# A new interleaving of the pieces of a two-layer decoder, and its unread products moved

## What was changed

The string `MERGED` is exchanged for another interleaving of the same parts: no track changes, and no engine gets a part more or less. Seventeen of its twenty lines differ, the first twelve nearly throughout, the next five in places. In `IDLE` the unread products move: the digits sum to 125 before and 124 after. Since the banks are handed out along the string, their assignment follows. No other line of the program changes. The diff, cut in the string:

```diff
--- before.py
+++ after.py
@@ -208,33 +208,33 @@
 SIGNS = "ABCDEFGHIJKLMNOPQRSTUVWXYZabcdefghijklmnopqrstuvwxyz0123456789!#$%&()*+,-./:;<=>?@"
 
 IDLE = (
-    "000000600300000200000120030052050320000501400000000000000000000000000000000000000000000000000000000000000000"
+    "000000600022000202000120030042020040010601400000000000000000000000000000000000000000000000000000000000000000"
     "000000000000000000000000000000000000000000000000000000000000000000000000000000000000000000000000000000000000"
-    "000000000000000000000000000000000000000000000000000000000000000000000000000000000000000006510401000210000000"
-    "000000000000000000000000000000000000000000000000000000000000000000000000000000000000928509050000000000000000"
-    "000000000000000000000000000000000000000000000000000000000000000000000000000000000000000000000000000000000020"
-    "142201000000000000000000000000000000000000000000000000000000000000000000000000000920000000000000000000000000"
+    "000000000000000000000000000000000000000000000000000000000000000000000000000000000000000008320201010000000000"
+    "000000000000000000000000000000000000000000030000000000000000000000000000000000000000927509050000000000000000"
+    "000000000000000000000000000000000000000000000000000000000000000000000000000000000000000000000000000000000040"
+    "113102000000000000000000000000000000000000000000000000000000000000000000000000000920000000000000000000000000"
     "0000000000000000000000000"
 )
 
 MERGED = (
-    "334634343C4C5ACCB4AA6(B4%CB6*4AC3B6BC4A46(ABAB6B3)C4CAB3BCA4CAABBB3CC3B4C334A4CBABA6B(BACCABBCACA5BBBA(ACC%B",
-    "BC*A(8C)A!BBA!BA9C!BBAC9ACC89B!BFBGAFCG3CBFC(FGFH(AHABFCGABFBBAHFCGFCBCFHGA%CBF*(BA)HABAB5FCGAFCBCBAAC8HBB3B",
-    "!F4!GA9A!FC96FCBCB839C34!ABABH4FHBAMGACFLGMFCBCBALFCAGHAB(BFBKHFLCGKF(BMFHG3CFC%HA*FBCGA(AB)FB5BAHACFGCFCBB3",
...
-    "FbXVHPaUQb9PTV!PQUHFQxWaxPxHxPVTMZQUPRVxaUxLTWZxQx9PTWPQPR8VxQWx9PxbVxPTTPQU!MFQxRVxaUxGbTPTWxLPPQReFVxgQTFG",
-    "xTxPxPQWhPRKxQFxLHxGTKPMPQPFRQTPHPQFRhGTPFRTFHGFFHGFFHcGFFHGFFHH22M22h2L2M22LJbKLKbaMbKMaXZZndbnxbxxaxxbxaxx",
...
+    "334634343C4C5ACCB4AA6(BB%C4A*46C3BB(64ACA4)ABBB3C4CAB3CBA4CAABBB3CC3B4C334A46CBA6(BAB6BA(CCABBC%C*A(ABB)5BAC",
+    "ACBBCAAC8BB!BA!A9C!BBAC9ACC89!BB(FBGA(FCGACFBCBFHGCAFBBFHGFAHABACFGC3CBFBC3A46HABFB5BGAACFCBFBCGFHC8HBF!G!F9",
+    "!FH9AH3B8M439%4!A*(FB)GALACFGCFCBBAHACFGMABFBCBACBFBCLACFGHFBHBGA(ABACFCBFBCGFHCAA(BAHBBFCGACFBCB3H85K!%LFC*",
...
+    "bUVFXHVP(aUQPTVUbQPWQxHVPTxaUMxPxPVRZQU!TQxWLxP9xxWPTQP8MVxRQxaPxW9xPTV!TPRZQUbTFVxQxUGTxWPxaLPPReQKFgTLxVQx",
+    "FxGxTPbhPQWPRFxQxGHxKTPMPQPFRQTPHPQFRhGTPFRTFHGFFHGFFHcGFFHGFFHHJ2M22h2L2M22L2bKLbKaMbKMaXZZndbxbxxxaxbxxaxn",
...
```

More of the change, by code:

```diff
@@ L220 @@
 MERGED = (
-    "334634343C4C5ACCB4AA6(B4%CB6*4AC3B6BC4A46(ABAB6B3)C4CAB3BCA4CAABBB3CC3B4C334A4CBABA6B(BACCABBCACA5BBBA(ACC%B",
-    "BC*A(8C)A!BBA!BA9C!BBAC9ACC89B!BFBGAFCG3CBFC(FGFH(AHABFCGABFBBAHFCGFCBCFHGA%CBF*(BA)HABAB5FCGAFCBCBAAC8HBB3B",
-    "!F4!GA9A!FC96FCBCB839C34!ABABH4FHBAMGACFLGMFCBCBALFCAGHAB(BFBKHFLCGKF(BMFHG3CFC%HA*FBCGA(AB)FB5BAHACFGCFCBB3",
-    "C84HB3!F4!GAA9B!AB6A9CFCB8CBF9!ACAFHBBHABGMAFLCGFMBC3LCFBCA4KF(BBALG(AHBACFGCFCBBFCGAH3BHABKB5FMAFCGAC%BCF*B",
-    "CA8HBBA(H)3BF!4!G3A94!FC9ACB3CBF4C8GAHFB9FHB!AH6FBMGA(LFGFM(LCFGHKABCFBCLACKAMBFBBAHGKCFMBAFBGAFCNxCxFxxGCxA",
@@ L226 @@
[L226 to L230, removed]
@@ L231 @@
-    "FbXVHPaUQb9PTV!PQUHFQxWaxPxHxPVTMZQUPRVxaUxLTWZxQx9PTWPQPR8VxQWx9PxbVxPTTPQU!MFQxRVxaUxGbTPTWxLPPQReFVxgQTFG",
-    "xTxPxPQWhPRKxQFxLHxGTKPMPQPFRQTPHPQFRhGTPFRTFHGFFHGFFHcGFFHGFFHH22M22h2L2M22LJbKLKbaMbKMaXZZndbnxbxxaxxbxaxx",
-    "aZZNaaZWajkZnjWjkbVj2kWjlV2jjlckUNkj2WWja2kZlajnVZkWjbV2UjYbjkja2lljVnbkUlca2UjVZTjTajlVZkUbk2PVnjQUaTkbPWPQ",
-    "2jXjQxlVTPxkxPbxQP2UnjQxRVjxxUbkxTPTaW2PQPxbQxWaxPxlVZRQPWTPTRVjxxjbTQxUbkPPQl2ZRPdajVbTjQUlaPWPakZQnRZaPcTj",
-    "RajTVkWZljna2ZkjbX2jlajkZlj2aZkbj2jbkjnaljkbjla2jcnjlkZaj2WkZj2bjkj2kleanljgjkj2jkjlh2ljWnkj2VljWkjbV2bkUjWj",
@@ L236 @@
-    "Wkj2VlUlkjYWnhjlV2bjjalkbkj2jVl2kUajUVZjbVjbkhUa2ljVnbjklUa2jWlkVj2UlnVUZadXZrWannZWaZVWajVZbkUVjnaUkjWcZ2kj",
-    "rjV2laWjkqj2jkljqZ2knjpbjkjl2bjkjal2ljnkbjla2jqjkZk2qajnqpjjlkrslZnkj2bjp2jkljla2bjkjle2kgjnjkj2jklhjnl2jkqj",
+    "334634343C4C5ACCB4AA6(BB%C4A*46C3BB(64ACA4)ABBB3C4CAB3CBA4CAABBB3CC3B4C334A46CBA6(BAB6BA(CCABBC%C*A(ABB)5BAC",
+    "ACBBCAAC8BB!BA!A9C!BBAC9ACC89!BB(FBGA(FCGACFBCBFHGCAFBBFHGFAHABACFGC3CBFBC3A46HABFB5BGAACFCBFBCGFHC8HBF!G!F9",
+    "!FH9AH3B8M439%4!A*(FB)GALACFGCFCBBAHACFGMABFBCBACBFBCLACFGHFBHBGA(ABACFCBFBCGFHCAA(BAHBBFCGACFBCB3H85K!%LFC*",
@@ new lines @@
+    "GK!3BA69(FB!4)M9A3BH8F49!AHACFGC3CBFBCGAFBMBA4HF(BAGALCFCBFBCGFHCAAHBABMBACFLCFBCBGACAFHBB(BAGFC3CBCFGHF5A8B",
+    "CAHBFB!G3!K64%A9(*L!)AB9KCFCBC3F4MA8BCA9A!B3BHFBHGAM4FCLFGCBCAFBMGACALFHB(BABAFCGFCBCBAKCALKHBB3MB3F46G53K4F",
+    "MFG3HNxA4xHxFxxCxAxFCBxBCGFC8HBHF!GAN!ABA9(B!AC9FCB8CFB9CAA!B%BHF*BHGNAMFLCGFMBC3LCFGHF(AHABFC)GABFTTBBAHFCG",
+    "FCBCAFHBGCAABF5BB3HP46KQ3(LT34K4(PMAQFxCxGxFCxBCPAHQ8BTCAP!BB!AQ%P9*(B!P)xAQRx9xPxCTPTQCP8QxRF9xB!TAxGCAxPTB",
+    "CPQPRAQxBxATBTBPxCxPQCPFBxRQxxCFxTTHPHPQ(PAxQAxBPxPCQPAQRBARBTBPCTPQ3CBPRAFBRTG(TAMFGCFLCXAHBFB5BAGMAFCLFCBC",
@@ new lines @@
+    "BFGH8CcHBF!GFWF!GFW9FVHG%WF*HV(FH)GUbFUWFYHWKALAVHKBBW!VbVaUM9VMUXLbAXVMaUCVCZLCUb8BWK9L!AVKCBFMBAGUFVbGKFMa",
+    "BUAFWBNxxGxFWxxAxVbxxWaZFdHVCFaCUBAVCABUGANWBFBBHZVGWFWaFGCZAaWBZAVHaNBFWHVZCFbGUHa8WWZFa!V!ZUc9FWYHVFTbTVGU",
+    "bUVFXHVP(aUQPTVUbQPWQxHVPTxaUMxPxPVRZQU!TQxWLxP9xxWPTQP8MVxRQxaPxW9xPTV!TPRZQUbTFVxQxUGTxWPxaLPPReQKFgTLxVQx",
+    "FxGxTPbhPQWPRFxQxGHxKTPMPQPFRQTPHPQFRhGTPFRTFHGFFHGFFHcGFFHGFFHHJ2M22h2L2M22L2bKLbKaMbKMaXZZndbxbxxxaxbxxaxn",
+    "aZZNaaZWjakZnjWjkbVj2kWjlV2jjlckUNkj2WWja2kZlajnVZkWUbjYV2jbjkja2lljVnbkUlca2UjVZTjTajlVZkUbk2PVnjQUaTkbPWPQ",
@@ L238 @@
+    "2jXjQxlVTPxkxPbxQP2UnjQxRVjxxUbkxTPTaW2PQPxlQbjxWaxjxPRVZQWTPTklxPRjxQxjbVTP2bPQUlRPaZQdbTVPaPURaQZWTkPanZjR",
+    "cajTkZlnVj2WaZkjbX2jlajkZlj2aZkbj2jbkjnaljkbjla2jcnjlkZaj2WkZj2bjkj2kleanljgjkj2jkjlh2ljWnkj2VljWkjlV2bbkUjW",
+    "jkWj2jVlWknjhlVb2jjlkUYVj2kUla2UVbjVkUajjhkZlnVj2bjbkU2ajlbjkWlVj2aUlnVUXZadZrWnanZWaVZWajVZbkUVjnaUkjWcZ2kj",
+    "rjV2laWjkqj2jkljlZ2kqnjpbjkj2bjkja2lljnkbjla2jqjkZk2qajnqpjZlkrsljbnpj2kjla2jbkjl2jkjle2kgjnjkj2jklhjnl2jkqj",
     "2jkjq2klpjnlqjksjlnkj2jlp2jqkhjlp2jjlksk2jnjkjl2jknjl2jkjhl2jkjl2kjjkjlnj2kjl2jkjl2jkhjl2kjjkjl2jnkjl2jklj2l",
```

## The program it belongs to

```python
x = ln(x + causal_attention_16_heads(x, W_attn, W_proj))       # norm 0
x = ln(x + sum_e gate_e * (proj_out_e @ relu(proj_in_e @ ctx)))# as called: x is the layer's input,
                                                               # ctx_512 the weights, itok the experts
x = ln(x + moe_top2(x, 8 experts, 128 -> 128 -> 128))          # norm 2, first routed stage
x = ln(x + causal_mean(x))                                     # norm 3
x = ln(x + cross_attention(x, ctx_512))                        # norm 4
x = ln(x + moe_top2_softmax(x, 8 experts, 128 -> 512 -> 128))  # norm 5, second routed stage
```

## Baseline

| | |
|---|---|
| time, median of 3 runs | 778.0 us (777.11 to 781.34) |
| profiled execution, its own time | 781.27 us |
| span of the profiled execution | 779.2 us |
| TensorE matmuls busy | 696.0 us (89%), 6000 records |
| VectorE / ScalarE / GpSimd busy | 533.2 / 477.3 / 400.3 us |
| mean granted TensorE clock | 0.967 |
| chain that ended last | TensorE 70%, VectorE 12%, issue 5%, ScalarE 4%, GpSimd 4%, DMA 3% |

### Profiler output for the unedited kernel

One profiled execution on the slowest core, in us unless ns is written; L12 is line 12 of the kernel. 1 busy time (PEld: TensorE's weight loads), 2 busy tenths in 40 slices (PEclk: granted clock), 3 DMA queues, 4 the chain that ended last, 5 costly groups with the idle time before them and its releaser, 6 DMA issues.

```text
span 779.2 us, 18368 instructions
## 1 busy us (share of the span) xinstructions
PE 696.0 (89%) x6000; PEld 596.4 (77%) x6013; DVE 533.2 (68%) x2063; ACT 477.3 (61%) x1231; POOL 400.3 (51%) x449
## 2 busy tenths in 40 slices
PE   7878999999999999997999998799998898979870
PEld 5557878888888989894778895488997688869770
DVE  5687888888898887899888856557575476113334
ACT  4635475575646667646757742497768766636562
POOL 4824420603347615386471077771277747767760
PEclk9999999999999999999999998799999999999895
DMA  7970000000021216210213636577575567867622
GB/s 233 283 198 1 16 1 16 1 2 14 1 59 53 70 42 167 62 43 17 66 55 83 164 112 223 180 202 204 161 191 176 148 180 211 229 178 199 171 74 84
DMA packets 113387, 89.03 MB, mean 114 GB/s; under 512 B 21776, under 2 KB 96912, under 8 KB 113024
## 3 DMA queue, kind: packets, MB, share of 16 engines
q1 hardware_dynamic: 103936, 69.10, 32.0%
q0 software_dynamic: 8928, 17.38, 7.7%
q10 hardware_dynamic: 432, 1.39, 0.5%
HBM read 60.51 MB, written 27.52 MB: 113 GB/s over the span
## 4 chain that ended last, share of the span: by engine, by line
PE 70%; DVE 12%; issue 5%; ACT 4%; POOL 4%; DMA 3%; DVEq 0%; SPq 0%; ACTq 0%; POOLq 0%
PE mix L1376 14%; PE hid L1401 9%; PE mix L1422 9%; PE hid L1358 4%; PE light L1328 4%; PE hid L1360 4%; PE hid L1359 4%; PE light L1316 3%; PE light L1307 3%; POOL rows_back L761 3%; PE light L1233 2%; PE light L1385 2%; ACT x_all L882 2%; PE light L1256 2%; PE light L1338 2%
## 5 line engine op out<-in xcount | busy, mean ns | idle before, releaser
L746 POOL DMA_INDIRECT rows_sorted<-x_all,slot x128 | 124.1, 970 | 92.4 <-DVE slot L1156 55.0
L761 POOL DMA_INDIRECT rows_back<-rows_done,slot x112 | 107.0, 955 | 70.8 <-issue 40.2
L916 ACT ACTIVATE hidden_s<-hid,early 128x128 f32<-128x128 f32 x340 | 96.7, 370 | 46.6 <-PE hid L1401 46.4
L1376 PE MATMUL mix<-late 128*128 128x128 f32 x1024 | 124.9, 276 | 0.0
L1376 PEld LDWEIGHTS mix<-late 128*128 128x128 f32 x1024 | 120.4, 192 | 3.3 <-issue 1.4
L1108 DVE TENSOR_TENSOR rows_y<-mix,b_out 128x128 f32<-128x128 f32 x170 | 43.2, 288 | 104.0 <-PE mix L1422 91.3
L902 ACT ACTIVATE late<-hid 128x512 f32<-128x512 f32 x128 | 75.3, 597 | 62.9 <-PE hid L1360 56.9
L1401 PE MATMUL hid<-rowsT,early 128*128 128x128 f32 x680 | 95.0, 285 | 9.5 <-issue 9.1
L1422 PE MATMUL mix<-late,hidden_s 128*128 x680 | 93.3, 281 | 10.2 <-ACT hidden_s L916 4.9
L1401 PEld LDWEIGHTS hid<-rowsT,early 128*128 128x128 f32 x680 | 86.5, 200 | 14.0 <-issue 12.9
L1422 PEld LDWEIGHTS mix<-late,hidden_s 128*128 128x128 f32 x680 | 84.6, 195 | 14.3 <-issue 14.3
(11 more groups left out here) (160 smaller groups left out, 1422.4 us busy)
## 6 DMA issues: line engine op xcount, KB each, us to landing
early<-in_w_in SPq DMA_DIRECT2D x85, 258.0 KB
rows<-rows_sorted SPq DMA_DIRECT2D x38, 256.0 KB, 3.3
rows_done<-rows_y SPq DMA_DIRECT2D x33, 256.0 KB, 2.6
staged<-in_w_in SPq DMA_DIRECT2D x85, 64.5 KB
rows_sorted<-rows SPq DMA_DIRECT2D x2, 1984.0 KB, 13.0
x_all<-in_x SPq DMA_DIRECT2D x8, 256.0 KB, 4.9
rows_sorted<-x_all,slot POOLq DMA_INDIRECT x128
late<-in_w_out SPq DMA_DIRECT2D x1, 2048.0 KB, 10.8
```

The source lines that it names most:

```text
L746: pool.indirect_dma_start(out=rows_sorted[p], out_offset=bass.IndirectOffsetOnAxis(slot[p, st][:, TILES * k + i, c:c + 1], 0), in_=x_all[: ...
L761: pool.indirect_dma_start(out=rows_back[n % 2][:, c, i], out_offset=None, in_=rows_done[p], in_offset=bass.IndirectOffsetOnAxis(slot[p, st ...
L916: ins = act.activation(hidden_s[st][:, k % 2, j * P:(j + 1) * P], hid[:, n % 2, j * P:(j + 1) * P], ACT.Relu, bias=staged[st][:, r, place[ ...
L1376: ins = pe.matmul(mix[:, m % 2, i * D:(i + 1) * D], hidden[:, k % 2, c, i * P:(i + 1) * P], w_out[2][:, e, c], start=(c == 0), stop=(c == ...
```

## Measured

Faster: a run takes 1.1% less time than it did.

The new kernel takes 769.9 us (median of 4, 769.23 to 770.45) against 779.2 us of the old one beside it (median of 4): ratio 0.9885, 95% interval [0.9853, 0.9917]. Repeated later on another chip it took 769.4 us against 776.6 us, ratio 0.991 [0.9877, 0.9943]. So it is faster by 7 to 9 us; the forecast was 3. The profiled execution took 769.35 us, its span 767.5 us, at a mean granted clock of 0.975 (0.967 before). The profiled execution of the old kernel took 781.27 us, near the long end of its spread (772.9 to 782.8 us in 28 later executions), so the two traces differ by 11.9 us, more than the 7 to 9 us.

What follows compares the result with a forecast made beforehand. It took TensorE as the bound from 78 to 351 us and chains of short pieces elsewhere in the first 507 us; 3.6 us and 1 us won, less 1.6 us, made 3 us less: 775 us, range 767 to 784 us.

Steps and rivals of the forecast that it cites:

- a fifth of the 18.2 us of idle time from 351 to 507 us: TensorE's idle time there, 9.3 us to 468 us and 8.9 us after; a fifth, 3.6 us, was to be won.
- the clock of 0.82 from 468 to 507 us: Granted clock in the last stretch of short-piece chains, where TensorE idles for 8.9 us; no separate gain was claimed for it.
- one unread product less at 0.4 us: Whole kernel: the diff's digits take unread products from 125 to 124, at 379 ns each worth 0.4 us.
- the clock only as a danger: Case for slower: pieces queue behind late ones, unread products miss gaps, clock sags; 8 us more, 786 us; slower by over 0.5%: 0.24.
- TensorE bounds 78 to 351 us: There TensorE idles for only 0.9 of 273 us at full clock, so order can win almost nothing.
- the 1.6 us that it set against the gain: Loss allowed for new small waits between 78 and 351 us: 1.6 us.
- the 1 us that it counted as won at the start: Gain of 1 us from the wait at the start, part of 15.2 us TensorE idle time before 78 us.
- The chain behind the last dense product: From 468 to 507 us, last group's combine, normalise, context, scores: dependent pieces, so its length stays in any order.
- The large waits named: Waits behind the idle time: score shift ahead of unread products 6.5 us, context turn 6.6 us, normalised rows 5.2 us.

## Afterwards

### Why the prediction was right in direction and too small

**The main cause** is the new joint order of the engines, above all between the first context product of the cross-attention and the last dense product. With the new order but the unread products where the old kernel had them, the kernel took 771.1 us against 777.5 us, ratio 0.9929, some 5.5 us of the 7 to 9 us, and that stretch was 5.3 us shorter than in the old kernel's trace. With the old order and only the products moved it took 775.5 us, ratio 0.9972, some 2.2 us. The two are not to be added up, though 7.7 us would fit: either change alone brought TensorE's busy time in the stretch from 112.2 to some 109 us, so both win back the same time at the lower clock. Only the order took idle time away (from 9.2 to 7.0 us; with the products alone it was 9.95 us).

**Where.** Cut where both kernels have made the same pieces, that stretch took 121.4 us before and 114.8 us after. Five profiled executions with the new order there took 114.8 to 116.7 us; one with the old order and the products moved took 119.2 us. With this stretch alone exchanged the kernel took 773.3 us (ratio 0.9949), with the first part and this stretch 771.1 us (0.9915). What the first part adds lies within the intervals, and an effect of the order behind the last dense product is not shown. The prediction took a fifth of the 18.2 us of idle time from 351 to 507 us, 3.6 us, as the gain. Between the two traces 3.35 us of idle time went, about as much as it said, and 3.25 us of matmul time that it hadn't in its sum. These sizes rest on one trace of the old kernel; the five with the new order there had 5.8 to 7.6 us of idle time against its 9.2 us.

**The missing term: time at the lower clock.** The prediction read the clock of 0.82 from 468 to 507 us but passed over the 0.97 from 351 to 468 us. There the trace of before had 6.8 us at the lower level (1.2 of 2.4 GHz), called half-clock time here. Busy time in this stretch was 112.2 us, and 109.0 to 109.3 us in each of the six executions that kept the full clock. So 6.8 us at half the clock cost about 3 us. The Trainium skill, "TensorE: Matmul & The Clock Gate", section "Terms", takes the penalty as about the throttled time times one less the ratio; with a half that is an estimate of 3.4 us for the 6.8 us. This trace agrees roughly.

What brought the clock down is not shown. The half-clock time stood behind short waits (2.1, 1.0 and 0.7 us the longest), but with the products moved there were waits of 1.9, 1.7 and 1.4 us in the stretch and the clock stayed full. The size is uncertain too: the only other trace with the old order and the old products in that place, of the kernel with two pieces moved further on, had 3.4 us of half-clock time there.

Whole executions bound what it is worth. Of 28 executions of the old kernel, the five at a mean clock of 0.974 to 0.976 averaged 775.8 us and the eight at 0.967 or 0.968 averaged 779.4 us: 3.6 us for 0.0081 of mean clock, or 0.45 us for each 0.001. The products alone went with a mean clock of 0.9746 over ten executions, against 0.9708 over the 28; at that rate this is 1.7 us, most of their 2.2 us. The order alone went with 0.9743, or 1.6 us of its 5.5 us, and both together with no more, 0.9753. So by this rate the clock is worth some 2 us of the 7 to 9 us, whichever of the two keeps it. At an equal mean clock (775.8 us against 769.2 to 770.5 us) about 6 us remain; of these the traces place 3.35 us, the idle time between the marks, and where the rest lies is not shown.

**The products.** The prediction put one unread product less at 0.4 us: its sum counted them and left out what their places do; it named the clock only as a danger, if they land outside the gaps. By the digits they are 125 and 124; four stand before a dense product, which makes none, so 121 and 120 run. The number is beside the point: the places alone gave 2.2 us, with the clock kept between the marks, while idle time there didn't fall (9.2 and 9.95 us).

**What held, and what didn't.** The prediction said that TensorE bounds 78 to 351 us and that order wins almost nothing there, and nothing was won; the 1.6 us that it set against the gain for new waits there didn't come (idle time 0.9 us before, 0.5 us after). Nor did the 1 us that it counted as won at the start (idle time in the first 78 us: 15.2 us before, 15.4 us after). The chain behind the last dense product was said to keep its length in any order: up to a causal mean (L1450) it took 35.2 us before (475.1 to 510.3 us) and 35.5 us after (466.9 to 502.4 us). That is no test, since the compute engines make the same pieces in the same order there in both kernels. The large waits named (for a score shift, for the context turn, for the normalised rows) fell only from 18.3 to 15.6 us in all. The time lies near the lower edge of the range given, 767 to 784 us. That it lies inside is in part luck: the sum lacked the matmul time that came back, and two of its terms, the 1 us and the 1.6 us, didn't come and nearly cancel.

**Why an order, and not a place.** The table of waits tempts one to move just the pieces that wait. Two dense products were moved ahead of two pieces that had waited 1.1 and 1.4 us, as they stand in the new order too, with the other engines left as they were: the kernel took 780.9 us against 776.6 us, ratio 1.005. The two waits went, but TensorE waited 3.4 us at the first move for VectorE's sum of an earlier product, which stood behind a cross-attention's scores, an attention sum and a layernorm's refinement, and the product itself then took 3.8 us at the lower clock instead of 2.0 us. In the new kernel VectorE makes that sum ahead of the scores and the refinement, and the same product starts without a wait. My theory that the two waits would go without others in their place fell here. To move VectorE's sum along with the product, and nothing else, was not tried.

**Open.** Which of the many exchanges in the middle stretch carry the 3.35 us was not tried. Nor is it shown what the first part and the end give on their own: of the two comparisons of the whole change with the old kernel, one has an interval (0.9877 to 0.9943) that overlaps that of this stretch alone (0.992 to 0.9977), and the other (0.9853 to 0.9917) just does not.

### What to carry to other kernels

Compare two orders of the same work between marks at which both have done the same set of pieces, and split the difference into idle time, busy time and clock; fixed windows mix them. When engines share a few banks, a piece that waits is the end of an order on several engines: moved on one engine alone, it met a wait of 3.4 us here in place of one of 1.1 us. So look first at which part frees its bank, and what stands ahead of that part. Read a granted clock of 0.97 as a term of the sum: in the traces here it was worth about 3 us, as much as the idle time that went.

### What was not expected of the hardware

The mean granted clock varied from 0.964 to 0.978 between 28 executions of the old kernel, and the time from 772.9 to 782.8 us with it; a difference of 3.5 us between two single traces, as behind the last dense product, is within that. In the kernel with two pieces moved, a single wait of 3.4 us went with 5.2 us in all: the 3.4 us, and 1.8 us more for the product behind it at the lower clock. Moving unread products, which nobody reads, and nothing else gave 2.2 us, and the traces show the full clock kept where the old kernel had lost it.
